# q and k computed with the weights stationary, and three steps of later stages moved

### Which function is being tuned?

```python
def attention(hidden_states, w_attn, b_attn, w_proj, b_proj):   # B, S, D = 4, 256, 512; 32 heads of 16
    qkv = hidden_states @ w_attn + b_attn
    q, k, v = jnp.split(qkv, 3, axis=-1)
    ...
    scores = jnp.einsum('bqhd,bkhd->bhqk', q, k) * SCALE          # SCALE = 1/16
    scores = jnp.where(causal[None, None], scores + bias[None], -jnp.inf)
    attn = jax.nn.softmax(scores, axis=-1)
    ...
    return out @ w_proj + b_proj

def expert_outputs(h, w1, b1, w2, b2):                             # 3 experts, 2 per batch
    pre = jnp.einsum('bsd,edf->ebsf', h, w1) + b1[:, None, None, :]
    act = jnp.stack([jnp.tanh(pre[0]), jax.nn.gelu(pre[1], approximate=False), jax.nn.silu(pre[2])])
    return jnp.einsum('ebsf,efd->ebsd', act, w2) + b2[:, None, None, :]

x = x + attention(layernorm(x), ...)
x = x + ffn(layernorm(x), ...)
x = x + mlp(layernorm(x), ...)       # silu(gate) with the smaller half set to zero, times up, then down
x = x + ffn(layernorm(x), ...)
```

### Which lines change?

q and k are computed with the weights stationary (128 columns of the weight) and all 256 tokens moving, so that they come out turned; each of the four parts is 24 matmuls of 256 columns. The eviction to `qk_tok` and the transposes are gone; the biases come as columns and are added by ScalarE and VectorE where the parts are cut, each in two halves; SCALE goes into q's weight and bias. Batch 0 makes both parts of q first. In the later batches two parts stand ahead of the turning of the maxima, and the first store of parts ahead of the sending of the maxima. Besides, the first `check` stands two blocks of the gate earlier, the sum of tile T - 2 of the MLP stands right behind the last search, and the second biases of the ffn's last tile are added before its product is there.

```diff
-        qk_tok = sb("qk_tok", [P, TB, 2 * D], F32)
+        qk_bias = sb("qk_bias", [P, 2, HT], F32)
...
-        bias_qkv = sb("bias_qkv", [P, 3, D], F32, b2_at)
+        bias_v = sb("bias_v", [P, D], F32, b2_at)
...
+        def turned_order(b):
+
+            return (0, 2, 1, 3) if b == 0 else (0, 1, 2, 3)
+
+        def place(b, f):
+            return turned_order(b).index(f)
+
         def turn_bank(b, f):
-            return ps[:, (2, 3, 4, 5)[f] if b == 0 else (0, 1, 3, 4)[f], :]
+            return ps[:, 2 + f, :] if b == 0 else work[f % 2]
...
             load_part(0)
-            sp.dma_start(bias_qkv[:, :, :].rearrange("p a n -> p (a n)"),
-                         b_attn.partition_broadcast(P)).then_inc(bias_qkv_in, 16)
+            sp.dma_start(qk_bias[:, :, :], b_attn[0:2 * D].rearrange("(p s m) -> p s m", s=2, p=P)).then_inc(qk_bias_in, 16)
             load_part(1)
             sp.dma_start(bias_cols[0:D // NBIAS, :], b_proj.rearrange("(p n) -> p n", n=NBIAS)).then_inc(bias_in, 16)
             sp.dma_start(bias_cols[D // NBIAS:P, :], b1_in.rearrange("e (p n) -> (e p) n", n=NBIAS)
                          ).then_inc(bias_in, 16)
             sp.dma_start(x_sb[:, TB:2 * TB, :], x_v[:, TB:2 * TB, :]).then_inc(x_next, 16)
             load_part(2)
+            sp.dma_start(bias_v[:, :], b_attn[2 * D:3 * D].partition_broadcast(P)).then_inc(bias_v_in, 16)
...
             for b in range(B - 1):
+                write_cuts(b + 1, 0)
                 send_maxima(b)
-                write_cuts(b + 1, 0)
                 write_cuts(b + 1, 1)
...
-                nc.scalar.copy(wqkv_hi[:, n], wqkv_raw[:, n]).then_inc(wqkv_high, 1)
+                nc.scalar.mul(wqkv_hi[:, n], wqkv_raw[:, n], SCALE if n == 0 else 1.0).then_inc(wqkv_high, 1)
...
-                need(act, tr_ps, b, f + 1)
-                nc.scalar.copy(parts[:, side, pair, 0, :, :],
-                               turn_bank(b, f).rearrange("p (h t) -> p h t", h=2)).then_inc(part1.sem, 1)
+                need(act, tr_ps, b, place(b, f) + 1)
+                if b == 0 and f == 0:
+                    act.wait_ge(qk_bias_scaled, 1)
+                for i in range(2):
+                    last = nc.scalar.activation(parts[:, side, pair, 0, i, :], turn_bank(b, f)[:, i * S:(i + 1) * S],
+                                                ACT.Identity, bias=qk_bias[:, side, 2 * pair + i:2 * pair + i + 1])
+                last.then_inc(part1.sem, 1)
...
             first_part(0, 0)
-            first_part(0, 1)
             second_part(0, 0)
             first_part(0, 2)
+            second_part(0, 2)
+            first_part(0, 1)
             second_part(0, 1)
             first_part(0, 3)
...
                 first_part(b + 1, 0)
+                second_part(b + 1, 0)
+                first_part(b + 1, 1)
+                second_part(b + 1, 1)
+                first_part(b + 1, 2)
+                if b == 0:
+                    second_part(1, 2)
+                first_part(b + 1, 3)
+                if b == 0:
+                    second_part(1, 3)
                 maxima(b)
-                first_part(b + 1, 1)
-                for f in range(2):
-                    second_part(b + 1, f)
-                for f in range(2, 4):
-                    first_part(b + 1, f)
-                for f in range(2, 4):
-                    second_part(b + 1, f)
+                if b >= 1:
+                    second_part(b + 1, 2)
+                    second_part(b + 1, 3)
                 attend(b)
...
-            def query(b, j):
-                need(dve, q_ps, b, j + 1)
-                nc.vector.scalar_tensor_tensor(out=qk_tok[:, j, 0:D], in0=work[0], scalar=SCALE, in1=bias_qkv[:, 0, :],
-                                               op0=ALU.mult, op1=ALU.add).then_inc(q_out.sem, 1)
-
-            def key(b, j):
-                need(dve, k_ps, b, j + 1)
-                nc.vector.tensor_tensor(qk_tok[:, j, D:2 * D], work[1], bias_qkv[:, 1, :], ALU.add
-                                        ).then_inc(k_out.sem, 1)
...
-                nc.vector.tensor_tensor(wqkv_lo[:, n], wqkv_raw[:, n], wqkv_hi[:, n].bitcast(F32),
-                                        ALU.subtract).then_inc(wqkv_low, 1)
+                nc.vector.scalar_tensor_tensor(out=wqkv_lo[:, n], in0=wqkv_raw[:, n], scalar=SCALE if n == 0 else 1.0,
+                                               in1=wqkv_hi[:, n].bitcast(F32), op0=ALU.mult, op1=ALU.subtract
+                                               ).then_inc(wqkv_low, 1)
...
             def residue(b, f):
                 side, pair = f % 2, f // 2
-                need(dve, part1, b, f + 1)
-                if f >= 2:
-                    need(dve, part3, b, f - 1)
-                nc.vector.tensor_tensor(resid[:, f % 2, :].rearrange("p (h t) -> p h t", h=2),
-                                        turn_bank(b, f).rearrange("p (h t) -> p h t", h=2),
-                                        parts[:, side, pair, 0, :, :], ALU.subtract).then_inc(res1.sem, 1)
+                k = place(b, f)
+                need(dve, part1, b, k + 1)
+                if k >= 2:
+                    need(dve, part3, b, k - 1)
+                for i in range(2):
+                    last = nc.vector.scalar_tensor_tensor(
+                        out=resid[:, k % 2, i * S:(i + 1) * S], in0=turn_bank(b, f)[:, i * S:(i + 1) * S],
+                        scalar=qk_bias[:, side, 2 * pair + i:2 * pair + i + 1], in1=parts[:, side, pair, 0, i, :],
+                        op0=ALU.add, op1=ALU.subtract)
+                last.then_inc(res1.sem, 1)
...
-            dve.wait_ge(bias_qkv_in, 16)
-            dve.wait_ge(bias_scaled, 1)
-            query(0, 0)
-            attention_low(2)
-            key(0, 0)
-            query(0, 1)
+            dve.wait_ge(qk_bias_scaled, 1)
+            residue(0, 0)
             dve.wait_ge(x_next, 16)
             ln_moments_of(1)
-            key(0, 1)
-            for f in range(4):
-                residue(0, f)
+            attention_low(2)
+            residue(0, 2)
             ln_rows(1)
+            residue(0, 1)
+            residue(0, 3)
+            dve.wait_ge(bias_v_in, 16)
             for j in range(TB):
                 value(0, j)
             for j in range(TB):
                 turned_rows_low(1, j)
-            query(1, 0)
+            residue(1, 0)
             dve.wait_ge(ranks_set, 3 * E)
 
             def early(g):
                 if g == 0:
-                    key(1, 0)
+                    residue(1, 1)
                 elif g == 2:
-                    query(1, 1)
+                    residue(1, 2)
+                elif g == 4:
+                    residue(1, 3)
 
             def steady(b, g):
                 if g == 0:
                     for j in range(TB):
                         turned_rows_low(b + 1, j)
                 elif g == 5:
-                    query(b + 1, 0)
-                    key(b + 1, 0)
+                    residue(b + 1, 0)
                 elif g == 6:
-                    query(b + 1, 1)
+                    residue(b + 1, 1)
 
             for b in range(B - 1):
                 maxima(b, early if b == 0 else lambda g: steady(b, g))
-                key(b + 1, TB - 1)
-                residue(b + 1, 0)
-                residue(b + 1, 1)
                 if b >= 1:
-                    x_plus(b - 1, 0)
-                residue(b + 1, 2)
-                residue(b + 1, 3)
-                if b >= 1:
-                    x_plus(b - 1, 1)
+                    residue(b + 1, 2)
+                    residue(b + 1, 3)
+                    for j in range(TB):
+                        x_plus(b - 1, j)
                 attend(b)
...
-            def finish(ffn, n, after):
-                need(dve, ffn.y_ps, n, 1)
+            def second_bias(ffn, route, n):
+                x = x_sb[:, n, :]
                 if n == 0:
                     dve.wait_ge(b2_here, 16)
-                x = x_sb[:, n, :]
-                nc.vector.tensor_tensor(x, ps[:, Y_BANK, :], x, ALU.add).then_inc(ffn.y_add.sem, 1)
-                need(dve, ffn.y_add, n, 1)
+                if n < T - 1:
+                    need(dve, ffn.y_add, n, 1)
+                else:
+                    need(dve, ffn.row, n, 1)
+                    need(dve, route.mag, n, 1)
+                    need(dve, route.groups[1].coef, 0, 1)
                 for e in range(E):
+                    if e >= 1:
+                        need(dve, ffn.b2_add, n, e)
                     nc.vector.scalar_tensor_tensor(out=x, in0=b2_row[:, e, :], scalar=coef[:, n, e:e + 1], in1=x,
                                                    op0=ALU.mult, op1=ALU.add).then_inc(ffn.b2_add.sem, 1)
-                    need(dve, ffn.b2_add, n, e + 1)
+
+            def finish(ffn, route, n, after):
+
+                x = x_sb[:, n, :]
+                need(dve, ffn.y_ps, n, 1)
+                if n == T - 1:
```

(166 more changed lines are left out.)

### What did one profiled run look like?

One profiled execution on the slowest core, in us unless ns is written; L12 is line 12 of the kernel. 1 busy time (PEld: TensorE's weight loads), 2 busy tenths in 40 slices (PEclk: granted clock), 3 DMA queues, 4 the chain that ended last, 5 costly groups with the idle time before them and its releaser, 6 DMA issues.

```text
span 719.5 us, 9856 instructions
## 1 busy us (share of the span) xinstructions
PE 664.0 (92%) x3656; PEld 480.4 (67%) x3656; DVE 484.1 (67%) x905; ACT 338.8 (47%) x520; POOL 81.1 (11%) x185
## 2 busy tenths in 40 slices
PE   4887999999988879999999899999999879999996
PEld 3665677677666557887777565665756555778775
DVE  6647595796589769786794636456365785868555
ACT  4203643612633663532459968466374804435231
POOL 4302002101200020001060010010100300100000
PEclk9989999999999999999999999999999989999999
DMA  8393511521844140000260000000004004000000
GB/s 295 102 267 115 166 46 47 155 67 38 257 148 152 72 158 1 0 1 1 92 221 3 0 1 0 1 2 0 0 1 160 16 0 176 2 29 15 15 30 30
DMA packets 31618, 51.85 MB, mean 72 GB/s; under 512 B 3289, under 2 KB 16988, under 8 KB 30015
## 3 DMA queue, kind: packets, MB, share of 16 engines
q1 hardware_dynamic: 31186, 49.64, 21.5%
q10 hardware_dynamic: 384, 1.57, 1.0%
HBM read 42.61 MB, written 8.40 MB: 71 GB/s over the span
## 4 chain that ended last, share of the span: by engine, by line
PE 77%; DVE 14%; DMA 2%; ACT 2%; issue 2%; SPq 1%; POOL 1%; ACTq 1%; DVEq 0%; POOLq 0%
PE ps L1835 13%; PE ps L1974 12%; PE ps L1802 12%; PE ps L2035 10%; PE ps L1627 7%; PE ps L1978 5%; DVE nmax L1060 3%; PE ps L1677 2%; PE ps L1743 2%; PE ps L1811 2%; DVE nmax L1057 1%; PE ps L1733 1%; DVE prodT L1561 1%; PE ps L1700 1%; PE ps L1804 1%
## 5 line engine op out<-in xcount | busy, mean ns | idle before, releaser
L2035 PE MATMUL ps<-wdT,prodT 128*128 128x512 f32 (+1 forms) x176 | 78.5, 602 | 0.4
L2035 PEld LDWEIGHTS ps<-wdT,prodT 128*128 128x128 f32 (+1 forms) x176 | 33.1, 192 | 41.2 <-issue 38.8
L783 ACT ACTIVATE probsT<-ps 128x1536 f32<-128x1536 f32 x32 | 46.1, 1449 | 23.6 <-PE ps L1733 23.4
L822 ACT ACTIVATE funs<-ps 128x512 f32<-128x512 f32 x16 | 9.6, 598 | 97.5 <-PE ps L1804 81.3
L1561 DVE COPY prodT<-ps 128x512 f32<-128x512 f32 (+1 forms) x24 | 13.8, 599 | 42.7 <-PE ps L2024 42.3
L1137 DVE SCALAR_TENSOR_TENSOR junk<-x_sb,gate_row 128x512 f32<-128x512 f32 x48 | 41.1, 857 | 1.0
L659 POOL TENSOR_SCALAR ln_spread<-ln_moments 128x1 f32<-128x1 f32 x24 | 7.7, 321 | 301.5 <-DVE ln_moments L1131 301.4
L1404 DVE SCALAR_TENSOR_TENSOR x_sb<-b_row,coef,x_sb 128x512 f32<-128x512 f32 x48 | 37.9, 790 | 1.7
L1060 DVE TENSOR_REDUCE nmax<-ps 128x4 f32<-128x1024 f32 x32 | 38.8, 1212 | 0.0
L756 ACT CAST parts<-ps 128x512 bf16<-128x512 f32 x16 | 9.1, 587 | 61.9 <-PE ps L1662 61.8
L949 ACT ACTIVATE sign_junk<-mlp_size_next,minus_guess 128x1376 bf16<-128x1376 f32 x24 | 34.6, 1443 | 0.8
(11 more groups left out here) (278 smaller groups left out, 1689.8 us busy)
## 6 DMA issues: line engine op xcount, KB each, us to landing
cuts<-parts SPq DMA_DIRECT2D x16, 384.0 KB, 3.1
qst<-cuts SPq DMA_DIRECT2D x48, 128.0 KB, 2.9
w_first_raw<-in_L_ffn_w SPq DMA_DIRECT2D x6, 1024.0 KB, 9.2
w_second_raw<-in_L_ffn_w SPq DMA_DIRECT2D x6, 1024.0 KB, 9.0
kst<-cuts SPq DMA_DIRECT2D x36, 128.0 KB, 2.7
wqkv_raw<-in_L_attn_a_w_attn SPq DMA_DIRECT2D x3, 1024.0 KB, 9.5
wdT<-in_L_attn_b_w_down SPq DMA_DIRECT2D x1, 2560.0 KB, 10.1
wg_raw<-in_L_attn_b_w_gate SPq DMA_DIRECT2D x1, 2048.0 KB, 8.3
```

The costliest lines, as they stand in the source:

```text
L783: nc.scalar.activation(probsT[:, g % 2, :].rearrange("p (k n) -> p k n", k=3), slot[g % 2], ACT.Exp).then_inc(exp_ok.sem, 1)
L2035: last = nc.tensor.matmul(ps[:, Y_BANK, :], prodT[0:m, c, :], wdT[0:m, c, :], start=(c == 0), stop=(c == IC - 1))
```

### How fast was the old version?

| | before |
|---|---|
| time, median of 3 runs | 723.75 us (722.05 to 724.3) |
| profiled execution, its own time | 721.25 us |
| its span in the trace | 719.5 us |
| granted TensorE clock, mean | 0.984 of full |
| TensorE busy | 664.0 us (92%), 3656 matmuls |
| VectorE busy | 484.1 us (67%) |
| ScalarE busy | 338.8 us (47%) |
| GpSimd busy | 81.1 us (11%) |
| TensorE's share of the chain of waits | 77%, VectorE 14% |

### What did the forecast say?

Until about 250 us attention bounds, TensorE nearly full only in middle batches, otherwise waiting at four points for a chain through other engines; 3.5 + 1 + 4.7 + 1.3 = 10.5 us off 723.75 gives 713.3 us, range 706.5 to 720.

### What happened to the run time?

The kernel now needs 1.2% less time.

The changed kernel takes 715.19 us, median of 4 runs (714.54 to 716.6), against 722.9 us for the kernel before in the same comparison (721.24 to 724.3): a ratio of 0.9884, 95% interval 0.9843 to 0.9925. The profiled execution took 714.72 us with a span of 713.0 us, 6.5 us less than the span before; the medians differ by 7.7 us.

What follows compares the result with a forecast made beforehand.

Steps and rivals of the forecast that it cites:

- the start: Start of attention: first store of parts at 26.4 us, not 29.88, without eviction and transposes; 3.5 us gained.
- the first batch: First batch of attention: 1 us gained, where VectorE loses its evictions.
- the last check: TensorE's check before the MLP's last tile: with the tile's sum ahead of logits and router weights, 4.7 us gained.
- the end: End of the kernel: three additions of 0.76 us leave the path but delay the last split some 1.0; 1.3 gained.
- the first check: TensorE's first check: 0 counted; it comes earlier, but the last tile's second biases delay the split before it.
- The middle batches: Attention's middle batches: 96 matmuls at 0.13 us, 12.5 us a batch against 12.9; 0 gain counted.
- The strongest way against me: q and k matmuls: each takes a weight load's 0.199 us, three batches lose 20 us, time 733; chance of slower 0.07.

### Why the prediction came out right, and where its reasons failed

The forecast was 713.3 us, from four gains: 3.5 us at the start, 1 us in the first batch, 4.7 us at the last check and 1.3 us at the end, with nothing from the first check. The time, 715.19 us, lies 1.9 us above that, inside the range of 706.5 to 720. The gain was less near: 10.5 us were forecast, the medians show 7.7 and the two traces 6.5. The main cause of the outcome is the sum of one MLP tile moved ahead of VectorE's logits and router weights, for which a check on TensorE waits (a matmul that counts the rows for which the search failed): that edit alone, made to the kernel before, took 715.4 us against 722.96, ratio 0.9895 (0.9834 to 0.9956), while the new q and k alone took 722.72, ratio 0.9995 (0.9971 to 1.0018).

- **The last check: right in mechanism, too small.** I counted the 4.7 us by which VectorE's sum comes earlier. It gained 6.1 us: the 3.79 us for which TensorE stood, and 2.3 us because its clock was granted at 0.51 behind that wait, so that 12 matmuls took 5.22 us in place of 2.97. The time by which the releasing instruction moves was the wrong measure: TensorE had other work for a part of it, and the clock was left out.
- **The start and the first batch: the step that failed.** "3.5 us gained" and "1 us gained in the first" were added to the end of the kernel as if nothing stood between. The first store came 1.45 us earlier and not 3.5, since VectorE's rows of the next batch now stand ahead of two remainders (what is left of a part of q or k behind its first bf16 cut); the first scores came 2.2 us earlier; and by batch 1 the kernel was 0.75 us behind. In the new order the last k part stands ahead of the last three scores, so the rows' maxima, which the softmax needs, end at 62.9 us again; with that part moved behind those scores they were turned 1.5 us earlier. TensorE then stands for 3.2 and 3.8 us, where before it stood for 0.3 and 2.3, and runs the first turned scores at a clock of 0.50 in place of 1.00. Keeping it at work there with matmuls that nothing reads gave 1.17 us back by batch 1, which shows what the clock costs; the last k part moved between the last scores and the turning of the maxima gave 0.74, both in one execution each.
- **The middle batches: 0 counted, 1.0 us gained.** I took 0.13 us for a matmul of 256 columns and 0 for the stage. They take 0.119, so a batch has 11.4 us of q and k in place of 12.9. Two batches gained 1.0 us in all, a third of the 3.0 by which their work shrank: as I had said, the three stores of the maxima hide behind less work, and the chain of waits now goes through ScalarE's last part and those stores, 118.17 to 122.67 us. TensorE has only a heads' projection of 3.0 us to do meanwhile and waits 1.42 us.
- **The first check: 0 was not it.** The early second biases of the first ffn cost 3.8 us, 1.91 of waiting and nearly all the rest in slow matmuls; with them put back the kernel took 712.76 us. With the earlier check 2.2 us came back up to the down product and 0.7 behind it: the 2.34 us for which TensorE stood there, and slow matmuls behind it, were gone. That is read from the traces; the check was not moved back alone.
- **The end: 1.0 us for 1.3.** The three additions left the end, 2.3 us as counted, and delayed the last split into a high and a low part by 1.3 us where I had 1.0.
- **The strongest way against me did not occur.** Weight loads show 0.2 us in the trace, yet the matmuls of 256 columns came every 0.119 us. The Trainium skill (TensorE: Matmul & The Clock Gate, "Back-to-back issue gap") gives 262 cycles for 256 columns as the gap of isolated matmuls, 0.109 us by my estimate at 2.4 GHz; the trace shows 0.010 more.

So the total came near in part by luck. Of the 4.5 us counted for attention 0.3 reached the end, no more than two executions of the same attention differ by; around the first check 0.9 were lost on balance; and one term gave 1.4 us more than counted. In the traces that is 0.3 - 0.9 + 6.1 + 1.0 = 6.5 us against 10.5. The forecast also set out from 723.75 us, 0.85 above the median of 722.9 in the comparison.

What stays open: at 249 us the kernels were up to 1.5 us apart and at 276 us 0.7, leaving aside the one with the first ffn's biases back, whose matmuls were slow at 249.7 us already. Whether attention's gains would reach the end if the 3.43 us wait at the start of the first ffn were gone was not tried.

### What carries over to other kernels?

Price a wait of TensorE by the wait and the slow matmuls behind it, and read the granted clock behind it in the trace: here a wait of 3.79 us cost 2.3 us more in slow matmuls and one of 1.91 us 1.8, nearly half of the whole, but behind others of similar length the clock stayed at 1.00. Look first for a wait in which a short instruction stands behind longer ones that nobody waits for: a sum of 0.7 us moved ahead of 5 us of router work gave the whole measured gain (715.4 us with it alone, 715.19 with everything). And before adding up gains from early stages, find the next wait that all of them meet: here 2.2 us gained up to the first scores came back as longer waits of TensorE, 3.2 and 3.8 us in place of 0.3 and 2.3.

### What was not expected of the hardware?

TensorE's granted clock fell to its lower level after single waits far shorter than a stage: it was 0.51 behind 3.79 us (588.5 to 593.6 us, before), 0.50 behind 3.16 and 3.84 us (68.2 to 71.8 us, after), and 16 matmuls and transposes behind 1.91 us took 4.77 us in place of 3.01. The length of a wait alone did not decide it. Behind 2.32 us (68.29 us, before) the clock was 1.00, and behind 1.68 us (569.72 us, before) and 0.83 us (263 us) the matmuls kept full pace. At 249 us eight traces have the same waits of 1.2 and 0.7 us ahead of the first ffn; in seven the 12 matmuls behind them ran at full pace (3.04 us in the changed kernel), and in one, of a kernel with the same attention, they took 4.60 us at a clock of 0.52. The fall need not come at once either: behind the 3.43 us wait the changed kernel's first four matmuls took 1.20 us at 1.00, and only then did the clock fall, to 0.53 from 269.6 to 273.2 us. An earlier start behind such a wait need not bring an earlier return: TensorE resumed at 268.58 and at 267.43 us in two kernels, and both were back at full pace by about 274 us.
